# Relative-position scores from folded weights, with the two heads of a pair interleaved word by word

**Profiler page.** One profiled execution on the slowest core, in us unless ns is written; L12 is line 12 of the kernel. 1 busy time (PEld: TensorE's weight loads), 2 busy tenths in 40 slices (PEclk: granted clock), 3 DMA queues, 4 the chain that ended last, 5 costly groups with the idle time before them and its releaser, 6 DMA issues.

```text
span 391.6 us, 7464 instructions
## 1 busy us (share of the span) xinstructions
PE 350.0 (89%) x2618; PEld 285.4 (73%) x2626; DVE 293.4 (75%) x877; ACT 212.0 (54%) x381; POOL 120.8 (31%) x93
## 2 busy tenths in 40 slices
PE   7799989698988999979587799999989899999995
PEld 6465877586767788757366477888868677998895
DVE  1778648579666799889968899899977897655433
ACT  1372544225524455366946569875785358774441
POOL 0322000025344285526483436636102410003000
PEclk9999999799999999999969999999999999999999
DMA  7900199999997299469900000000000000000000
GB/s 264 343 22 1 23 375 184 199 306 277 162 228 289 90 149 218 156 238 209 154 2 3 0 0 3 3 0 2 1 28 3 1 0 28 2 0 29 3 0 27
DMA packets 53618, 39.33 MB, mean 100 GB/s; under 512 B 36295, under 2 KB 46927, under 8 KB 53326
## 3 DMA queue, kind: packets, MB, share of 16 engines
q1 hardware_dynamic: 51940, 36.66, 40.5%
q10 hardware_dynamic: 1642, 2.21, 1.7%
HBM read 21.10 MB, written 17.73 MB: 99 GB/s over the span
## 4 chain that ended last, share of the span: by engine, by line
PE 55%; DVE 19%; SPq 8%; DMA 7%; ACT 4%; issue 4%; POOL 1%; DVEq 0%; ACTq 0%
PE ps L1336 12%; PE ps L1209 8%; PE ps L1142 4%; SPq L445 3%; DMA outV<-in_wffn 3%; PE ps L1319 3%; PE ps L1320 3%; PE ps L1321 3%; DVE x L1010 3%; PE ps L1193 2%; PE ps L1170 2%; SPq L399 2%; DVE RF L745 2%; PE ps L1100 2%; DMA vo_scratch<-RS 2%
## 5 line engine op out<-in xcount | busy, mean ns | idle before, releaser
L1336 PEld LDWEIGHTS ps<-RE 128*128 128x128 f32 x512 | 60.6, 192 | 5.2 <-ACT RE L710 1.7
L1336 PE MATMUL ps<-RE 128*128 128x128 f32 x512 | 62.3, 276 | 2.0 <-DVE x L1010 2.0
L504 POOL TENSOR_TENSOR RS<-RS,mx 128x1232 f32<-128x1232 f32 x16 | 35.9, 2251 | 86.4 <-DVE mx L855 86.3
L710 ACT ACTIVATE RE<-ps,RL 128x512 f32<-128x512 f32 x64 | 43.7, 687 | 33.8 <-PE ps L1321 33.1
L1010 DVE SCALAR_TENSOR_TENSOR x<-ps,RL,x 128x128 f32<-128x128 f32 x128 | 35.9, 342 | 19.1 <-PE ps L1336 18.6
L508 POOL TENSOR_TENSOR RS<-RS,fac 128x1232 f32<-128x1232 f32 x16 | 36.1, 2254 | 34.2 <-DVE fac L865 34.0
L1209 PE MATMUL ps<-outV,RT 128*128 128x128 f32 (+1 forms) x320 | 39.0, 277 | 3.5 <-DVE x L949 1.3
L1209 PEld LDWEIGHTS ps<-outV,RT 128*128 128x128 f32 (+1 forms) x320 | 37.2, 192 | 5.5 <-issue 4.0
L818 DVE TENSOR_TENSOR RS<-ps,RS 128x512 f32<-128x512 f32 (+1 forms) x48 | 27.3, 581 | 12.9 <-ACT hw L600 5.7
L1142 PE MATMUL ps<-hr,hqs 64*128 64x108 f32 x512 | 33.6, 278 | 2.4 <-DVE RZ L807 1.9
L1142 PEld LDWEIGHTS ps<-hr,hqs 64*128 64x128 f32 x512 | 30.6, 187 | 5.1 <-ACT RZ L594 2.2
(11 more groups left out here) (164 smaller groups left out, 734.8 us busy)
## 6 DMA issues: line engine op xcount, KB each, us to landing
pos_scratch<-RZ SPq DMA_DIRECT2D x32, 432.0 KB, 5.1
RS<-pos_scratch SPq DMA_DIRECT2D x64, 154.0 KB, 5.5
vo_scratch<-RS SPq DMA_DIRECT2D x4, 616.0 KB
outV<-vo_scratch SPq DMA_DIRECT2D x4, 576.0 KB, 5.0
RE<-in_ew SPq DMA_DIRECT2D x2, 1024.0 KB, 6.1
x<-in_x SPq DMA_DIRECT2D x4, 256.0 KB, 9.7
out<-x SPq DMA_DIRECT2D x4, 256.0 KB, 2.2
outV<-in_wffn SPq DMA_DIRECT2D x1, 768.0 KB, 12.2
```

The source lines that it names most:

```text
L504: nc.gpsimd.tensor_tensor(s_heads(t), s_heads(t), wide(mx, t), ALU.subtract).then_inc(sm_sub, 1)
L710: nc.scalar.activation(ehT[:, j % EHR, :], ps[:, e1_bank(g, k), :], ACT.Silu, bias=eb1[:, k:k + 1]).then_inc(eh_done, 1)
L1336: last = nc.tensor.matmul(ps[:, e2_bank(g, e), D * k:D * k + D], ehT[:, (2 * j + i) % EHR, P * k:P * k + P], ew2[:, 2 * e + i, :], start=( ...
```

**Timings so far.**

| what | value |
|---|---|
| median of three runs | 394.03 us |
| the profiled execution, its own time | 393.4 us |
| its span in the profile | 391.6 us |
| TensorE busy | 350.0 us, 89% |
| VectorE busy | 293.4 us, 75% |
| ScalarE busy | 212.0 us, 54% |
| GpSimd busy | 120.8 us, 31% |
| DMA packets | 53618, of which 36295 under 512 B |
| moved | 39.33 MB |

**Computes.**

```
head_r = (_pos_emb(rpos) @ Wr).reshape(-1, D_V, N_HEADS)
hq = (q @ Wq).reshape(Bq, Lq, D_K, N_HEADS)
hk = (k @ Wk).reshape(Bq, Lk, D_K, N_HEADS)
hv = (v @ Wv).reshape(Bq, Lk, D_V, N_HEADS)
attn = einsum('bidn,bjdn->bijn', hq, hk)
idx = Lq - 1 - arange(Lq)[:, None] + arange(Lk)[None, :]
b_full = einsum('bidn,jdn->bijn', hq, head_r)
attn = attn + take_along_axis(b_full, idx[None, :, :, None], axis=2)
attn = attn + einsum('bjdn,d->bjn', hk, ub_w)[:, None, :, :]
d_full = einsum('jdn,d->jn', head_r, vb_w)
attn = attn + d_full[idx][None]
attn = softmax(where(attn_mask[..., None], -INF, attn / sqrt(D_MODEL)), axis=2)
out = einsum('bijn,bjdn->bidn', attn, hv) * sigmoid(q @ head_w)[:, :, None, :]
out = out.reshape(Bq, Lq, D_V * N_HEADS) @ Wo + residual
```

**Modification.** For each head n the position rows are multiplied once with that head's query weights: G[:, c, n] = Wq_n^T head_r[c, n]. A position step is then one product of the transposed queries with a window of G. The projections of the queries (`wqh`, `wql`, the old `h` steps) are gone; `a` makes the position rows of two heads, `h` folds one head. The bias products with `ub` and `vb` go in through the same products: the last of the 128 query features is replaced by 1 (the normalized features sum to zero, so its weight is subtracted from all others), and its weights are `ub` for the keys and `vb` for the positions; the ub product, its split into three bf16 parts and twelve row copies into `mov` are gone. The two heads of a pair are stored word by word in turn in G, in the position rows in DRAM, in the scores, the keys, the mask and the value rows: a skewed fetch takes 2 x 77 words in one piece, 616 bytes, where it took 77 words of one head, 308 bytes. The bytes are the same. Softmax passes see the heads as words two apart. The order lists of all engines are new (not shown).

```
+        G = G_[:, :].rearrange("p (k c h) -> p k c h", c=RPOS, h=2)
 def key_out(j):
-            hi, lo = (a[:, :, J * n:J * n + J] for a in (kh, kl))
+            hi, lo = (a[:, :, 0:NJ].rearrange("p b (k j h) -> p b k j h", j=J, h=2)[:, :, n // 2, :, n % 2] for a in (kh, kl))
 def s_heads(t):
-            return view(s_tile(t), J)
+            return s_tile(t).rearrange("p (k j h) -> p k h j", j=J, h=2)
 SyncE, ub_step
-                    for k in range(3):
-                        sp.wait_ge(u_done, k + 1)
-                        for b in range(B):
-                            r = J + B * k + b
-                            sp.dma_start(view(mov[r:r + 1, 0:NJ], J), uparts[0:NH, k, J * b:J * b + J]).then_inc(u_rows, 16)
 SyncE, ri_step
-                        skewed = bass.AP(block.tensor, block.offset + b * BLK * UNITS * UROW + BLK - 1, [[UNITS * UROW - 1, BLK], [WIN, NH], [1, J]])
+                        skewed = bass.AP(block.tensor, block.offset + b * BLK * UNITS * UROW + 2 * (BLK - 1), [[UNITS * UROW - 2, BLK], [2 * WIN, PAIRS], [1, 2 * J]])
 GpSimd, mx_step and nm_step
-                    return a[:, t % SR, :].unsqueeze(2).to_broadcast([P, NH, J])
+                    return by_head(a, t).unsqueeze(2).to_broadcast([P, PAIRS, J, 2])
 VectorE
+                def wt_step(_):
+                    nc.vector.tensor_tensor(wqU[:, :, 0:D - 1], wqT[:, :, 0:D - 1], wqT[:, :, D - 1:D].to_broadcast([P, PAIRS, D - 1]),
+                                            ALU.subtract).then_inc(wu_done, 1)
+                    nc.vector.tensor_copy(wqU[:, :, D - 1:D], ub.unsqueeze(1).to_broadcast([P, PAIRS, 1])).then_inc(wu_done, 1)
 TensorE, h_step
-                    for i in range(2):
-                        bank = ps[:, pair_bank(("h", n), i), :]
-                        cols = slice(P * (4 * u + 2 * k + i), P * (4 * u + 2 * k + i) + P)
-                        nc.tensor.matmul(bank, wqh[:, cols], q_hi_, start=True, stop=False)
-                        nc.tensor.matmul(bank, wqh[:, cols], q_lo_, start=False, stop=False)
-                        last = nc.tensor.matmul(bank, wql[:, cols], q_hi_, start=False, stop=True)
+                    for i in range(2):
+                        last = nc.tensor.matmul(ps[:, pair_bank(("h", n), i), 0:RHALF], wqT[halfrows(n), n // 2, :],
+                                                hr[halfrows(n), n // 2 % 2, RHALF * i:RHALF * i + RHALF], start=True, stop=True)
 TensorE, r_step
-                    for m in range(UH // 2):
-                        for i in range(2):
-                            rows = slice(DK * i, DK * i + DK)
-                            last = nc.tensor.matmul(ps[:, pair_bank(("r", n), i), WIN * m:WIN * m + WIN], hqs[rows, u % 2, m, s, :],
-                                                    hr[rows, 4 * u + m, w0:w0 + WIN], start=True, stop=True)
+                    for i in range(2):
+                        k0 = UH // 2 * u + UH // 4 * i
+                        last = nc.tensor.matmul(ps[:, pair_bank(("r", n), i), 0:UH // 2 * WIN], qTf[:, NBLK * g + s, :],
+                                                G[:, k0:k0 + UH // 4, w0:w0 + WIN, :], start=True, stop=True)
```

More of the change, by code:

```diff
@@ new lines @@
+m0.1 m0.2 fq1 pu12 m0.3 rl0 fg4 sp1 fg5 fh4 m0.4 rw0 fh5 ft4 m0.5 fg6 ex14 m0.6 fg7 ft5 m0.7 fh6 fh7 ft6 pt13 ft7 m0.8 pu13 m0.9 m0.10 gn1 m0.11 gh1
+m0.12 m0.13 pt14 m0.14 pu14 rn1 m0.15 ex15 m1.0 rh1 m1.1 fq2 rl1 fg8 m1.2 rw1 m1.3 fg9 m1.4 fh8 m1.5 fg10 fh9 ft8 m1.6 fg11 ft9 m1.7 pt15 fh10 fh11
+ft10 m1.8 pu15 ft11 m1.9 gn2 m1.10 gh2 m1.11 m1.12 m1.13 m1.14 rn2 m1.15 rh2 m2.0 fq3 rl2 m2.1 fg12 m2.2 rw2 m2.3 fg13 fh12 m2.4 ft12 fg14 fh13 m2.5
+ft13 fg15 fh14 m2.6 m2.7 fh15 ft14 m2.8 ft15 m2.9 m2.10 gn3 m2.11 gh3 m2.12 m2.13 m2.14 m2.15 rn3 rh3 m3.0 m3.1 m3.2 rl3 m3.3 m3.4 rw3 m3.5 m3.6 m3.7
@@ new lines @@
+r1.0.0 q2 r1.0.1 r1.0.2 v1.1 r1.0.3 qn3 v2.0 v2.1 c0 v3.0 c1 r1.1.0 v3.1 mx0 r1.1.1 r1.1.2 mx1 r1.1.3 c2 nm0 c3 r2.0.0 nm1 r2.0.1 r2.0.2 mx2 r2.0.3
+mx3 c4 c5 nm2 c6 mx4 r2.1.0 pv0 mx5 mx6 pv1 r2.1.1 c7 mx7 pv2 nm3 r2.1.2 r2.1.3 nm4 nm5 nm6 r3.0.0 pv3 r3.0.1 q3 r3.0.2 ya0 pv4 yn0 nm7 c8 r3.0.3 mx8
+r3.1.0 pv5 r3.1.1 fs0 r3.1.2 fq0 pv6 c9 mx9 r3.1.3 pv7 nm8 c10 nm9 fg0 fg1 fg2 pv8 c11 mx10 fg3 mx11 c12 fd0 mx12 c13 fd1 nm10 fd2 c14 fd3 gs0 nm11
+gn0 pv9 nm12 mx13 c15 ya1 go0 rs0 mx14 pv10 rn0 yn1 fs1 pv11 fq1 rl0 rw0 fg4 fg5 pv12 nm13 rb0 n0.0 fg6 fd4 n0.1 fg7 n0.2 fd5 nm14 fd6 fd7 gs1 ya2
@@ L118 @@
+m2.8 fd13 m2.9 ft15 fd14 m2.10 fd15 m2.11 n2.3 n2.4 gn3 m2.12 gh3 n2.5 go3 m2.13 m2.14 m2.15 n2.6 rn3 n2.7 rh3 m3.0 m3.1 rl3 m3.2 m3.3 n3.0 m3.4 rw3
+m3.5 m3.6 rb3 m3.7 n3.1 m3.8 m3.9 n3.2 m3.10 m3.11 n3.3 m3.12 m3.13 n3.4 n3.5 m3.14 m3.15 n3.6 n3.7
 """,
@@ L148, in build @@
         keyl = sb("keyl", [P, B * NJG], F32R)
-        mov = sb("mov", [MROWS, NJG], BF16)
-        stat = sb("stat", [MROWS, T, P], BF16)
+        mov = sb("mov", [J, NJG], BF16)
+        stat = sb("stat", [J, T, P], BF16)
         ctxT = sb("ctxT", [P, BJ])
@@ L183, in build @@
         hdq = sb("hdq", [P, T])
-        with nc.sbuf_tensor("wqh", [P, NH * DK], F32R) as wqh, nc.sbuf_tensor("wql", [P, NH * DK], F32R) as wql:
-            pass
         RF = sb("RF", [P, 3 * 1024])
-        with nc.sbuf_tensor("hr", [P, PAIRS * RPOS], F32) as hr_, nc.sbuf_tensor("hqs", [P, 2 * (PAIRS // 2) * 512], F32) as hqs_, \
-                nc.sbuf_tensor("RZ", [P, EHR * 512 + ECH * D], F32) as RZ:
+        with nc.sbuf_tensor("G", [P, NH * RPOS], F32) as G_, nc.sbuf_tensor("RZ", [P, SLOTS * UROW + NH * DK], F32) as RZ:
             pass
@@ L212, in build @@
         at[0] = 0
-        wr, wqT, wq = cut(RS, 1024), view(cut(RS, 1024), D), cut(RS, 1024)
+        wr, wqT, wqU = cut(RS, 1024), view(cut(RS, 1024), D), view(cut(RS, 1024), D)
         table = cut(RS, RPOS)
+        hr = view(cut(RS, 2 * RPOS), RPOS)
         at[0] = RING // 2 * NJ
@@ L218, in build @@
         wo = view(RF[:, 2048:3072], D)
+        qTf = view(RF[:, 0:T * P], P)
         at[0] = 0
@@ L232, in build @@
         headw = cut(outV, NH)
+        headl = cut(outV, NH)
+        ub = cut(outV, 1)
         at[0] = 0
@@ L273, in build @@
         in_x = [sem(f"in_x{g}") for g in range(GROUPS)]
-        in_q, in_ctx, in_wv, in_wk, in_wq, in_wqT, in_wo, in_ffn, in_small, in_const, in_mask, in_late, in_experts = (
-            sem(f"in_{n}") for n in ("q", "ctx", "wv", "wk", "wq", "wqT", "wo", "ffn", "small", "const", "mask", "late", "experts"))
+        in_q, in_ctx, in_wv, in_wk, in_wqT, in_wo, in_ffn, in_small, in_const, in_mask, in_late, in_experts = (
+            sem(f"in_{n}") for n in ("q", "ctx", "wv", "wk", "wqT", "wo", "ffn", "small", "const", "mask", "late", "experts"))
         pe_job, act_job, dve_job = sem("pe_job"), sem("act_job"), sem("dve_job")
-        const_done, wpart_done, mask_done, identb_done, quant_done, u_done, u_rows, ln0_done = (
-            sem(n) for n in ("const_done", "wpart_done", "mask_done", "identb_done", "quant_done", "u_done", "u_rows", "ln0_done"))
+        const_done, wpart_done, mask_done, identb_done, quant_done, wu_done, wv_done, ln0_done = (
+            sem(n) for n in ("const_done", "wpart_done", "mask_done", "identb_done", "quant_done", "wu_done", "wv_done", "ln0_done"))
         nm_done = sem("nm_done")
@@ L315, in build @@
         turn = {u: k for k, u in enumerate(turns)}
-        JOB_HR, JOB_HK, JOB_A, JOB_HV, JOBS = 0, 16, 24, 40, 48
-        JBANKS = 6
+        JOB_HK, JOB_A, JOB_HV, JOBS = 0, 8, 24, 32
+        JBANKS = 2
         both = lambda j: JOB_A <= j < JOB_HV
@@ L331, in job_out @@
         def job_out(j):
[L333 to L336, removed]
+            bank = ps[:, 4 + j % JBANKS, :]
             if j < JOB_A:
@@ L417, in vi_step @@
                         sp.wait_ge(out7, use7["qw", 0] + 1)
-                        sp.wait_ge(out7, use7["ub", 0] + 1)
-                    rows = scratch[b].rearrange("n j m -> (n j) m")
+                    rows = scratch[b].rearrange("k j h m -> (k j h) m")
                     sp.dma_start(values[:, 0:KCH - 1, b, :], rows[0:P * (KCH - 1), :].rearrange("(k r) m -> r k m", r=P)).then_inc(vo_in, 16)
@@ L435, in ri_step @@
                     if n == (0, 0):
-                        sp.wait_ge(wq_lo, 1)
+                        sp.wait_ge(act_job, acts[JOBS])
+                        sp.wait_ge(dve_job, dves[JOBS])
                     if n == (1, 0):
@@ L443, in ri_step @@
                     for b in range(B):
-                        skewed = bass.AP(block.tensor, block.offset + b * BLK * UNITS * UROW + BLK - 1, [[UNITS * UROW - 1, BLK], [WIN, NH], [1, J]])
-                        sp.dma_start(s_heads(GT * g + b)[BLK * s:BLK * s + BLK], skewed).then_inc(in_pos[g], 16)
+                        skewed = bass.AP(block.tensor, block.offset + b * BLK * UNITS * UROW + 2 * (BLK - 1), [[UNITS * UROW - 2, BLK], [2 * WIN, PAIRS], [1, 2 * J]])
+                        sp.dma_start(view(s_tile(GT * g + b), 2 * J)[BLK * s:BLK * s + BLK], skewed).then_inc(in_pos[g], 16)
```

(99 more changed lines are left out.)

169 lines of the change are left out of this document (70 added, 99 removed).

**Outcome.** New time over old: 1.0164, so slower.

The changed kernel takes 401.26 us (median of ten runs, 399.26 to 405.6) against 394.08 us before (ten runs, 393.01 to 396.39). The ratio is 1.0164, interval 1.0137 to 1.0192: 1.6% slower, where 382 us had been forecast. The profiled execution took 401.85 us, its span is 400.1 us.

A forecast was written before the change was run, and what follows sets the result against it. Up to about 200 us no one engine was taken to hold the kernel; an earlier attention stage would move the end, chiefly through the SyncE queue. Gains of 4, 5 and 3 us made 12 us, so 382 us, range 373 to 392.

The forecast's parts named there:

- TensorE's work comes out even: On TensorE, longer position steps (16 us) and folding (about 17) replace query projections (likely nearer 25) and the ub product (4.3).
- a first group starts and lands earlier: Group 0's start: with the ub row copies gone, against the folding that must precede it, 4 us were to be gained.
- the halved fetch issue brings 5 us: SyncE queue: skewed fetches issue in about 0.5 us instead of 0.886, gaining 5 us from fetches ahead of the value rows.
- a lighter VectorE brings 3 us: VectorE loses 11.8 us of evictions in the loaded stretch, gets about 7 us in the lighter first 50 us; 3 us gained.
- The way to slower that was named: Strided softmax passes and reductions cost 0.5 us for each of 64, half on the chain; 16 us of steps unhidden: 402 us; slower 0.09.

**Why the prediction was wrong.**

**The main cause.** The changed kernel puts more TensorE work ahead of group 0's skewed fetches than it takes away there, the fetches start 7 us later (64.5 us, 57.4 before), and this delay reaches the end, 401.3 us against 394.1. TensorE was busy 59.3 us ahead of the first fetch and not 51.0, and from 20 us on it waited only 0.6 us. Three measurements stand behind it. With 7.2 us of needless products put at that place into a kernel with the old projections and steps, the fetches started 6.4 us later and the kernel took 7.2 us longer (399.3 against 392.1). With the changed work under the old order lists (those of before, behind group 0's position steps), each stage from the first fetch to the end was 6.7 to 8.1 us late, and the kernel took 400.5 us. With the folding products and all position steps shortened under those lists it took 392.7 us. What TensorE does behind the front counts as well: shortening the position steps in groups 1 to 3 alone gave 2.4 us by the medians (4 us by the ratios), and with the front alone shortened the head start of 3.7 us at the first value product had shrunk to 0.7 us by the experts' second layer.

**That TensorE's work comes out even: right in the total, and the total was the wrong thing to count.** The forecast put 33 us in and about 29 us out, and called that even. Counted from each product's start to the next one's, 15.4 us came in with the longer steps (16 forecast) and 12.6 with the folding (17 forecast, less for overlap); 24.0 us of projections and 4.3 of the ub product went (25 and 4.3 forecast). That is 28.0 in and 28.3 out. But the folding lies ahead of everything, 12.6 us, and with it 4.1 us of longer steps ahead of the first fetch; there only the ub product, 4.3 us, and 7.6 us of projections left. The front got 4.8 us more from the exchange, and the products that both kernels have took 3.5 us longer there; why they did isn't shown. The other 16 us of projections left from behind the first fetch, where longer steps took 11 of them back, and no run shows a gain from the 5 us that remain. The forecast's own prices, sorted by place, would have warned: 17 us of folding and 4 us of longer steps ahead of the first fetch, against 4.3 us and about 6 us of projections.

**That a first group starts and lands earlier, 4 us: this step failed, with its sign.** What it says of the kernel before is in its trace. Group 0's first four position steps were copied out of TensorE's banks by 47.4 us, their stores to DRAM had to wait for the twelve ub row copies and were issued from 47.7 us on, and the copies of the other four steps waited for these stores to land, the first until 53.0 us:

```profile
38.53 8.44 SPq L399 DMA_DIRECT2D mov<-RZ  x12
47.07 0.52 SPq L407 DMA_DIRECT2D vo_scratch<-RS  x1
47.70 9.57 SPq L428 DMA_DIRECT2D pos_scratch<-RZ  x8
```

```profile
53.02 0.61 DVE L807 COPY RZ<-ps 128x432 f32<-128x432 f32 x1 [1.35 <-DMA pos_scratch<-RZ]
```

In the changed kernel this wait is gone: the seven stores ahead of the first fetch were each issued within 0.1 us of the copy. The first fetch was still issued 7 us later, because TensorE, with the folding to do first, came to the second four of group 0's position steps at 58.7 us and not at 50.7. TensorE had been busy 35.6 of the 37.4 us between 20 us and the first fetch before, so little of its waiting was there to win. The chain of waits names what came last; it doesn't say what comes last without it.

**That the halved fetch issue brings 5 us: the size of the issue was right, its worth wasn't.** It fell from 886 to 450 ns (about 500 forecast), with the same bytes. But in group 1 all fetches had been issued at 106.6 us and the scores waited until 115.1 for the last ones to land, 1.7 us later than before: the transfers themselves now come last. The interleaving by itself gave 2.6 us (392.1 us, ratio 0.9931, interval 0.9893 to 0.9969). The Trainium skill, "DMA: Bandwidth & Descriptors", Specifications, asks for at least 512 B in a transfer for full rate. The pieces went from 308 to 616 B. The packets of the queue that carries them took 40.5% of the DMA engines' time before and 33.3% after (35.9% with the interleaving alone), which agrees. The time from issue to landing of a fetch shows no steady gain: in the median 5.5 us before, 5.2 after, and 6.8 with the interleaving alone, where they were issued as fast.

**That a lighter VectorE brings 3 us: not seen.** Its projections' evictions (11.8 us) gave way to evictions of G (7.0 us), as forecast, and its busy time fell by 3.2 us. With old lists and whole work nothing of the 7 us was made good behind the front.

**The way to slower that was named** gave 402 us, near the measured time, by luck: its two terms are 16 us each (half of 64 passes at 0.5 us, and the longer steps), and no sum of the forecast leads from them to 402. Half of its reason was also wrong. The strided passes cost nothing: GpSimd's passes took 2250 and 2252 ns (2251 and 2254 before), VectorE's reductions 1426 and 1428 ns (1429 and 1430 before). The other half, longer steps that aren't hidden, is part of the cause by the 4.1 us of them that lie ahead of the first fetch.

**The new order lists** are neither the loss nor a cure. With the old ones behind group 0's position steps the kernel took 400.5 us, with the new ones up to group 0's FFN and the old ones behind it 404.3 us. They recover the front's delay by group 0's attention output (154.0 us, 154.6 before) and give it back by the first expert product (235.5 us, 221.9 before).

**What stays open.** How the 7 us split between folding, longer steps and the slower common products of the front. Under the new lists, cutting the steps alone gave next to nothing (399.8 us) and cutting the folding alone 4 to 5 us (397.1 us); under the old ones, the later steps gave 2.4 us, and the run with only the front cut had two usable times 4 us apart. The answer depends on the lists, and no run had both the new lists and both cuts. The kernels with shortened steps under the old lists also had less clock: TensorE was at its lower level for 33 to 36 us of their traces and for 23 with whole work, so their times may understate what a cut is worth; by how much isn't shown. No run changed the order of the work ahead of the first fetch, which was new too, and none took the ub row copies out alone.

**What to carry to other kernels.**

Folding weights moves work from every group to a place ahead of the first one. Count what is added in front of the first dependent transfer apart from the total: here an even total was 5 us more in front and 5 us less behind it, and 7.2 us of work put into the front of another kernel reached the end one to one. When adding such a total up, use one measure of time throughout: busy times with modelled tails on one side and start-to-start times on the other would have shown 6 us more work where there was none. When a queue is named on the chain of waits, look up what the engine behind it would be doing if the queue were free; if that ends a few microseconds earlier or later, removing queue time buys nothing. And a neutral sum on an engine that is 89% busy, and 99% busy in the stretch that everything waits for, is no reason to leave it out of the forecast.

**What the runs showed of the hardware.**

A product over 64 partitions is cheap where two of them, on the two halves, stand side by side. TensorE's timeline after, folding of two heads and of one (start us, us, records):

```profile
32.31 1.28 PE L1099 MATMUL ps<-RS 64*128 64x294 f32 x8
...
38.49 1.26 PE L1099 MATMUL ps<-RS 64*128 64x294 f32 x4
```

The eight records of two heads, four on each half, took as long as the four of one head on one half. The dearer new position step goes with this. Old and new step stream the same 864 columns, eight products of 108 or two of 432; the old ones ran on two halves at once and took 1.05 us (four steps in 4.19 us), the new ones need all 128 partitions and took 1.47 us (four steps in 6.04 us, with the tail of the last):

```profile
59.98 4.19 PE L1142 MATMUL ps<-hr,hqs 64*128 64x108 f32 x64
```

```profile
58.74 6.04 PE L1117 MATMUL ps<-G,RF 128*128 128x432 f32 x16 [0.43 <-DVE G L802]
```

The Trainium skill, "TensorEngine Tiling (Array Packing)", Key Properties, says that different tiles can load weights and multiply in parallel; these rows agree, with 1.28 us for eight records against 1.26 us for four.

Reading and writing with heads as words two apart cost VectorE, ScalarE and GpSimd nothing that these rows show: the eviction of 294 columns took 458 ns contiguous (L798) and 459 ns with every second word (L802), and ScalarE's copies of a position step took 520 ns (519 before).
